# GpSimd adds a row's residual ahead of its mask step, not behind it, in a two-layer graph kernel

**Profile.** How to read it: one execution, slowest core, us unless ns; L and a number is a source line. 1 busy time by engine, 2 the same in 40 slices (tenths; PEclk the granted TensorE clock), 3 DMA queues, 4 the chain that set the end, 5 groups by cost and what they waited for, 6 DMA issues and landing times.

```text
span 1484.5 us, 24998 instructions
## 1 busy us (share of the span) xinstructions
PE 1435.9 (97%) x8921; PEld 1118.3 (75%) x9013; DVE 1200.3 (81%) x1671; ACT 983.7 (66%) x1113; POOL 432.7 (29%) x239
## 2 busy tenths in 40 slices
PE   6999999999999999789999999999999999999999
PEld 3555555555554444689999999999999999999998
DVE  5666456455554678899999999999999999999991
ACT  3333211111110233789999999999999999999996
POOL 0000044544441100033333333333333333333330
PEclk9999999999999999899999999999999999999999
DMA  7999898888889988445555555555555555555500
GB/s 255 297 296 315 287 353 320 325 316 325 314 323 365 396 336 319 178 142 184 178 177 177 177 180 181 187 187 179 182 185 180 183 188 184 178 177 177 183 19 8
DMA packets 114388, 338.19 MB, mean 228 GB/s; under 512 B 9632, under 2 KB 58784, under 8 KB 89760
## 3 DMA queue, kind: packets, MB, share of 16 engines
q1 hardware_dynamic: 82656, 312.37, 60.7%
q10 hardware_dynamic: 31680, 25.17, 5.1%
HBM read 321.77 MB, written 15.73 MB: 227 GB/s over the span
## 4 chain that ended last, share of the span: by engine, by line
PE 85%; DVE 6%; ACT 6%; issue 3%; ACTq 0%; DMA 0%; DVEq 0%
PE psum L1054 34%; PE psum L915 25%; PE psum L1042 13%; ACT probT L734 3%; PE psum L989 2%; PE psum L997 1%; PE psum L928 1%; PE psum L1029 1%; PE psum L913 1%; PE psum L911 1%; PE psum L912 1%; ACT scratch L590 1%; DVE moments L1139 1%; DVE scratch L1282 1%; PE psum L947 1%
## 5 line engine op out<-in xcount | busy, mean ns | idle before, releaser
L1054 PEld LDWEIGHTS psum<-feats,probT 128*128 128x128 f32 x4416 | 514.3, 192 | 41.2 <-ACT probT L734 28.5
L1054 PE MATMUL psum<-feats,probT 128*128 128x128 f32 x4416 | 527.6, 276 | 6.3 <-ACT probT L734 1.4
L915 PE MATMUL psum<-ring_mem,gated 128*128 128x512 f32 x1008 | 450.1, 594 | 0.9 <-DVE gated L1272 0.9
L915 PEld LDWEIGHTS psum<-ring_mem,gated 128*128 128x128 f32 x1008 | 190.0, 191 | 207.1 <-issue 201.6
L734 ACT ACTIVATE probT<-psum 128x1024 f32<-128x1024 f32 x288 | 288.2, 1016 | 19.3 <-PE psum L1042 8.0
L524 POOL TENSOR_SCALAR mask<-stage 128x1024 uint8<-128x1024 f32 x46 | 127.4, 2769 | 376.8 <-DVE lows L1458 376.8
L524 POOL TENSOR_SCALAR mask<-early 128x1024 uint8<-128x1024 f32 x44 | 121.8, 2769 | 254.6 <-DVE lows L1458 254.6
L1042 PE MATMUL psum<-ident,stage 128*128 128x128 f32 x1152 | 141.8, 273 | 0.4 <-ACT stage L725 0.4
L725 ACT ACTIVATE stage<-stage,lows 128x3072 f32<-128x3072 f32 x48 | 137.0, 2854 | 0.0
L1042 PEld LDWEIGHTS psum<-ident,stage 128*128 128x128 f32 x1152 | 128.0, 141 | 6.7 <-issue 5.6
L1042 PE MATMUL psum<-ident,early 128*128 128x128 f32 x1056 | 129.9, 273 | 0.0
(11 more groups left out here) (142 smaller groups left out, 1702.7 us busy)
## 6 DMA issues: line engine op xcount, KB each, us to landing
ring_mem<-in_adj_cols_dram SPq DMA_DIRECT2D x144, 1024.0 KB, 6.6
early<-in_adj_dram SPq DMA_DIRECT2D x72, 512.0 KB, 4.2
stage<-in_adj_dram SPq DMA_DIRECT2D x72, 512.0 KB, 4.2
early<-in_adj_dram SPq DMA_DIRECT2D x24, 1024.0 KB, 4.8
stage<-in_adj_dram SPq DMA_DIRECT2D x24, 1024.0 KB, 4.8
early<-in_adj_dram SPq DMA_DIRECT2D x48, 256.0 KB, 2.8
stage<-in_adj_dram SPq DMA_DIRECT2D x48, 256.0 KB, 2.8
scratch<-carry ACTq DMA_DIRECT2D x12, 768.0 KB, 6.2
```

The costliest lines, as they stand in the source:

```text
L915: mm = pe.matmul(acc0[g % 3], gated[:, c * CB + j, :], slot0[:, j, :], start=c == 0 and j == 0, stop=stop)
L1054: mm = pe.matmul(acc1[j % 2], probT[u % 2][:, t * P:(t + 1) * P], feats[:, blk, :], start=blk == 0, stop=blk == NT - 1)
```

**Starting point.**

| | before |
|---|---|
| median of 3 runs | 1486.6 us (1486.54 to 1487.79) |
| profiled execution: its time, its span | 1486.28 us, 1484.5 us |
| PE, DVE, ACT, POOL busy, whole span | 97%, 81%, 66%, 29% |
| busy in 960 to 1120 us: PE, DVE, ACT, POOL | 157.87, 160.00, 157.84, 54.20 us |
| mask step of GpSimd (L524), mean of one | 2769 ns |
| residual add of GpSimd (L536), min, median, max | 457, 820, 1935 ns |

**Computes.**

```python
h = relu(layernorm(x))
x = x + gated_fusion(h, adj, ...)          # layer 0: sel_adj @ x_norm, two views mixed, layernorm
h = relu(layernorm(x))
H = h @ W.T + b                            # layer 1, from here on per row of nodes
s = H @ a_s;  r = H @ a_r
e = leaky_relu(adj * s + adj * r.T, negative_slope=0.2)
masked = where(adj > 0, e, -9e15)
x = x + softmax(masked, axis=1) @ H        # "x +" is the residual of the change
```

**Patch.** In GpSimd's loop over the halves, the residual add of a row tile, which stood behind the mask step of the same turn, now stands ahead of it, and has a wait of its own for the minimum of half n-2, the one that the mask step waits for. All other engines' programs stay as they are. The add of row 0 and of row 1 has a further step, a partial sum that ScalarE has scaled.

```diff
             for n in range(EH + 2, 2 * NT + 4):
+                if n % 2 == 1 and n >= 7:
+                    pool.wait_ge(half_low, min(n - 1, 2 * NT))
+                    add_residual((n - 7) // 2)
                 if n < 2 * NT:
                     first_columns(n)
-                if n % 2 == 1 and n >= 7:
-                    add_residual((n - 7) // 2)
```

**Effect.** The edit hardly moved the run time (+0.43%).

The changed kernel takes 1493.95 us, the kernel before, run beside it, 1487.54 us (medians of nine): the ratio is 1.0043, with a 95% interval of 1.0027 to 1.0059. It is slower by 6.4 us, where 1487.2 us was forecast. Some executions of most of these kernels, of the kernel before too, take 3 to 6 us more than the rest, so times are medians, and traces are compared by distances within layer 1.

The account below looks back on a forecast made before the run. The prediction took TensorE and ScalarE, holding each other at 18.10 us a row tile, to set the pace, not VectorE. It summed 1486.6 - 0.2 (returned at the end) + 0.8 (start) = 1487.2 us, range 1485.6 to 1489.2.

Parts of the forecast that it names:

- The gain of the product: Layer 1, VectorE's product beside GpSimd's add: 2.34 us instead of 2.54 in every half, 0.2 us less work each row tile.
- TensorE and ScalarE hold each other at 18.10 us: Layer 1: these two set the pace, not VectorE, so only about 0.2 us in all comes back; the rest becomes VectorE waiting.
- the sum for VectorE: Layer 1, VectorE's work: 0.2 us less for each row tile, some 9 us over 46, with nothing added for the later mask.
- the way to a slower end: Layer 1: VectorE's second step grows beside the later mask by 0.4 us net a row tile, near 1500 us; slower had 0.11.
- 0.8 us for it, once: Start of layer 1's stage: first mask behind the add that awaits ScalarE's partial sum; TensorE's next opening 0.6 to 1.1 us late.
- the drift of 0.04 us a row tile: Layer 1: VectorE's step recurs every 18.145 us, TensorE's every 18.10; VectorE starts ahead and loses 1.7 us in all.

**Why the prediction was wrong.**

**The main cause.** The changed kernel is 6.4 us slower because GpSimd's mask, pushed back 0.36 us by the add ahead of it, runs into VectorE's second step on the half (2048 columns, both inputs in SBUF), which follows the step that reads PSUM. That step grows from 2.27 to 2.58 us in one half of each row tile, more than the 0.20 us that VectorE's product step gains (2.54 to 2.34). VectorE's row tile goes from 18.145 to 18.24 us, and VectorE then sets the pace: TensorE's recurring step goes from 18.103 to 18.235 us, 5.4 us over 41 row tiles. Another 1.4 us go at the start of the stage. With the mask of those halves cut from 1024 to 864 columns, 160 of them made by nobody, and the add still ahead, the step took 2.44 us, VectorE's row tile 18.10, and the kernel 1488.21 us beside 1487.18 for the kernel before.

**The gain of the product was forecast rightly.** The prediction expected GpSimd's add, moved beside VectorE's step that reads PSUM, to leave the product at 2.34 us. The add beside the PSUM step takes 0.46 us, that step keeps its 1.27 to 1.28, and the product is at 2.34 us.

**That this gain would be worth nothing was right too.** The prediction said that TensorE and ScalarE hold each other at 18.10 us a row tile. With the odd masks cut to 512 columns VectorE's second step and product were at 2.28 and 2.35 us, VectorE had idle time (0.67 us of 160), and the time was 1488.31 us, no lower than with 864 columns.

**The step that failed** is the sum for VectorE: it took the gain of 0.20 us for the whole effect on a row tile and the later mask for free. The mask was named as the way to a slower end, with 0.4 us net a row tile and a chance of 0.11, but left out of the sum. (That price doesn't give the time beside it either: 0.4 us net in 46 row tiles are 18 us, near 1505 us and not near 1500.) Measured, the later mask is +0.30, so the net is +0.10 and not -0.20. The trace of the kernel before had it in one row: where the two adds and the mask of the start fell beside VectorE, the mask started 0.89 us behind the PSUM step, and the second step took 2.87 us instead of 2.28.

```profile
647.26 1.28 DVE L1443 SCALAR_TENSOR_TENSOR stage<-psum,s_col,stage 128x1024 f32<-128x1024 f32 x1
...
648.15 2.77 POOL L524 TENSOR_SCALAR mask<-early 128x1024 uint8<-128x1024 f32 x1
...
648.46 2.87 DVE L1446 SCALAR_TENSOR_TENSOR stage<-stage 128x2048 f32<-128x2048 f32 x1
```

The distances and durations fall on one line. Mask 0.23 us behind the PSUM step's start: 2.27. 0.48 (a memset ahead of it, no add): 2.48. 0.53 (once in the kernel before, nothing ahead): 2.52. 0.59 (the add ahead): 2.58. 0.89: 2.87. 1.13 (two adds ahead): 3.12. Beyond 0.30 us the step grows one for one. It comes up 1.20 us behind the PSUM step's start, so the line says that a mask keeps it from working during the first 0.9 us of the mask's 2.77: before, 0.23 + 0.90 = 1.13 us lay just under 1.20, with 0.07 us to spare, and the add used up 0.36. A memset of 340 columns in the add's place, with the add behind the mask as before, cost the same, 1494.64 us beside 1487.5: it is the delay that costs, not the add.

The Trainium skill, page "SBUF — State Buffer", section "Who interferes with whom", says that a VectorE instruction with two SBUF inputs contends with a GpSimd instruction that reads SBUF, and that one with at most one SBUF input, outside the 2-port perf modes, does not. By that rule the PSUM step is safe and the second step is not, and the traces agree: 1.27 to 1.28 us beside add, mask and memset, against 2.27 to 3.12 us. Of such a pair the same page, section "SBUF: two separate sides", says that whichever starts first gets the shared ports for the whole instruction and the other fully blocks. Here the measurement differs and decides: a mask of 2.77 us held the step for its first 0.9 us, and a mask shorter by 160 columns and 0.40 us shortened the step by 0.14 us only.

**The start was mis-sized.** The prediction saw that the first mask would wait for ScalarE's partial sum and set 0.8 us for it, once. At once it cost 1.4 us: about 0.5 by the first mask, as far as TensorE's next opening shows it, and most of the rest because the second odd half has two adds ahead of its mask as well (second step 3.12 us). And it cost a second time: VectorE enters the stage 1.6 us ahead of TensorE, and the delay eats this lead, so that its slower row tile counts from the beginning. With only those two adds moved the kernel lost 2.4 us and TensorE's step recurred every 18.143 us; with those two put back and all others ahead, 3.8 us of loss were left, by the medians. In the one trace of the first of these kernels the start cost 1.9 us and not 1.4; why is open. The prediction had read the drift of 0.04 us a row tile as safety. It was a reserve of 1.6 us over the whole stage, which a VectorE row tile of 18.24 us, 0.14 above TensorE's 18.10, uses up in some eleven row tiles (1.6 / 0.14).

Not tried was an add ahead that leaves the mask at its old start. That reading of SBUF is what the mask does in its first 0.9 us is only argued, from the 0.14 us that 160 columns are worth.

**What to carry to other kernels.**

When an instruction is moved ahead of another on a lightly loaded engine, the follower moves too: cost both against the busy engine beside them, by the start of each and not by overlap alone. A few odd rows in the trace before (here steps of 2.87, 2.52 and 2.50 us among some ninety of 2.28) may be the experiment that the change will repeat in every iteration; find what lay beside it. When two engines differ by a small period, work out the lead between them as a budget, since any one-time delay spends from it too.

**What the runs showed of the hardware.**

- By the line above, GpSimd's 1024-column mask holds back a VectorE step with two SBUF inputs for its first 0.9 us, though it runs 2.77 us; the rest of the mask costs the step nothing (2.27 us beside it, 2.28 without a mask at the end of the stage).
- GpSimd's 128-column add takes 0.46 us beside a VectorE step that reads PSUM and one SBUF input. Issued during a step with two SBUF inputs, it takes 0.75 to 0.82, and VectorE's next step of that kind takes 0.20 us longer.
- A memset of 340 columns on GpSimd (0.38 us) beside the PSUM step left that step at 1.27 us.
